# A two-layer mamba and mixture-of-experts kernel: GpSimd no longer adds pairs of states, TensorE sums both states of every unit, and the order of work is re-made

## The chip, the cores and the metric

One core of one Trainium2 chip. The time is the device's time of one execution in microseconds, the median of several runs of the same program. The engines of the core are TensorE (PE; PEld is its weight load), VectorE (DVE), ScalarE (ACT), GpSimd (POOL) and SyncE (SP, which issues most transfers).

## The reference

Eight sequences of 512 tokens of 256 channels go through four parts, each followed by a layer norm of input plus output. All is float32.

```python
# layer 0, mixer (mamba): 512 inner channels, 16 states, rank 16
x, z = in_proj(h);  x = silu(conv4(x) + conv_b)
dt, B, C = x_proj(x);  delta = softplus(dt_proj(dt) + b)
h = h * exp(delta * A) + delta * B * x;  y = sum over states (h * C)      # a scan over the tokens
out = out_proj((y + D * x) * silu(z))
# layer 0, experts: 16 experts of width 176, the best 4 of a token, and a shared one of width 704
# layer 1, mixer: h = h * sigmoid(A) + x * delta, 16 states, constant decay; sum, C_w, proj_out
# layer 1, experts: 8 experts of width 512, the best 2 of a token
```

## The kernel before

All five engines run written-out lists of work. `mixer_pieces` writes the pieces of the sixteen mixers one after the other in the order of `MIXERS` (m0, m1, m2, m3, m4, s0, m5, m6, s1, s2, m7, s3 to s7; m is the mamba mixer of a sequence, s the mixer of layer 1). Into the gaps between the units of one mixer it puts the output side of the mixer before (`out`, `ln`, `tr`, `rt`, `dsp`, and the scatters `sc`), the combines of experts' outputs (`cb`, by the table `COMBINES`), and the input side of the next mixer. `merged` interleaves these pieces with the expert steps (`f`, in the order of `F_STAGES`; a stage's last number is a count of empty steps ahead of it). It does so by a running cost of TensorE and VectorE from the tables `COST` and `SUB_COST`. `order_of` then moves some kinds of pieces of one engine a few places later (`LAG`). Each engine takes its list strictly in order; semaphores join them.

A mamba mixer has 32 units, each of one block of 128 channels and two of the 16 states. For one unit:

- GpSimd multiplies `u_buf` by two rows of B into one of the four slots of `ub` (L789, 128x1024), once TensorE has summed the unit that had this slot before (`reduced`).
- ScalarE makes the decays `da` in two PSUM banks (L875).
- VectorE scans each state (L1102) and multiplies it by its row of C back into `ub` (L1106), which raises `bank_free`.
- GpSimd adds the two states of the unit before (`add_pair`, L797), which raises `paired`.
- TensorE adds the sum into `y_ps` with the identity as weights (`sum_states`, L1346), four units to a bank; VectorE takes the bank (L1115, L1119, L1121).

A mixer of layer 1 has 16 units of two states; there TensorE has summed both states itself all along (L1354). GpSimd also issues the indirect transfers: `sc` sends each token to its experts' blocks (L831; four issues for a tile of 128 tokens in layer 0, two in layer 1), `cb` gathers the experts' outputs (L847), which VectorE weights and adds (L1247, four instructions a tile in layer 0). The layer norm of a mixer or a combine ends in four instructions of L1142. An expert step of layer 0 on TensorE is two transposes of the product before (L1475), two of tokens (L1483), two products into `gu_ps` (L1506) and two into `o_ps` (L1526); ScalarE makes the tanh (L897) and VectorE the gate product `h` (L1068, L1075). L1335 is the input projections, L1406 the output projection.

## Time and profile before

| | |
|---|---|
| median of 3 runs | 3310.15 us (3307.82 to 3314.1) |
| the profiled execution | 3312.49 us, its span 3310.7 us |
| busy: TensorE, VectorE, GpSimd, ScalarE | 77%, 69%, 50%, 34% |
| mean granted TensorE clock | 0.865 |

The profile is of one execution. Its span runs from the first to the last instruction; 1.8 us of the execution lie around it. Busy time of TensorE counts overlapping matmuls once. A float32 matmul leaves two records.

### The profile page before, as it was taken

To read this page: it belongs to the slowest core of one execution; us is meant where nothing else is said; L and a number is where in the kernel's file an instruction comes from. 1 tells how busy PE (TensorE), PEld (TensorE's weight loads), DVE (VectorE), ACT (ScalarE), POOL (GpSimd) and SP (SyncE) were. 2 spreads that over 40 slices of the span, in tenths; PEclk is the share of its full clock that TensorE was granted. 3 is DMA by queue.
4 is the path that set the end of the run, shared out by engine and by line. 5 is a ranking of instruction groups with operands and counts; after the bars stand their busy time and mean duration, and the time that the engine had idled before them with its cause. 6 is when DMAs were issued, how large, how long until landed. Compare 5 with 4: busy or idle time off the path is not lost.

```text
span 3310.7 us, 32790 instructions
## 1 busy us (share of the span) xinstructions
PE 2551.5 (77%) x8218; PEld 1418.8 (43%) x8218; DVE 2292.3 (69%) x3764; ACT 1125.2 (34%) x2224; POOL 1639.8 (50%) x1063
## 2 busy tenths in 40 slices
PE   3566788654877787788886898687898879788986
PEld 1124345333454634544453445444363434344544
DVE  6987888895898668887985377875537465556333
ACT  3342353432545223444430244441222232222222
POOL 4766455566566376556556146564405444334010
PEclk6667989777988989889998798998899898899898
DMA  4523455224565446756742366665465656468686
GB/s 177 194 84 127 142 184 170 93 64 152 195 192 196 140 150 224 248 170 207 239 144 102 132 205 235 213 220 192 169 215 175 234 197 235 153 226 279 208 292 218
DMA packets 318089, 611.97 MB, mean 185 GB/s; under 512 B 35280, under 2 KB 163408, under 8 KB 317648
## 3 DMA queue, kind: packets, MB, share of 16 engines
q1 hardware_dynamic: 299472, 559.53, 51.2%
q0 software_dynamic: 18432, 50.36, 4.4%
q8 instruction: 70, 1.15, 0.1%
q14 instruction: 115, 0.94, 0.1%
HBM read 509.08 MB, written 100.66 MB: 184 GB/s over the span
## 4 chain that ended last, share of the span: by engine, by line
PE 35%; DVE 19%; issue 12%; POOL 8%; DMA 3%; ACT 2%; SPq 0%; DVEq 0%; POOLq 0%; ACTq 0%
PE gu_ps L1506 10%; DVE da L1102 6%; PE o_ps L1526 5%; PE y_ps L1354 4%; POOL xs_dram L831 4%; PE mix L1335 3%; PE gu_ps L1499 3%; POOL ub L789 2%; DVE r L1247 2%; DVE ub L1106 2%; PE gu_ps L1475 2%; PE y_ps L1346 2%; POOL gat L847 2%; DVE tanh_f L1068 1%; PE o_ps L1519 1%
## 5 line engine op out<-in xcount | busy, mean ns | idle before, releaser
L789 POOL TENSOR_TENSOR ub<-u_buf,b_rows 128x1024 f32<-128x1024 f32 x256 | 605.4, 2367 | 500.7 <-PE y_ps L1346 493.4
L1506 PE MATMUL gu_ps<-gu_w,tx 128*128 128x352 f32 (+1 forms) x1604 | 719.2, 575 | 16.8 <-DMA gu_w<-gu_in 16.7
L1102 DVE TENSOR_TENSOR_SCAN da<-da,ub 128x512 f32<-128x512 f32 x512 | 625.9, 1222 | 104.2 <-POOL ub L789 65.7
L875 ACT ACTIVATE da<-delta,par 128x512 f32<-128x512 f32 x512 | 346.2, 690 | 442.9 <-DVE ub L1106 441.1
L1526 PE MATMUL o_ps<-dn_w,tx 88*128 88x256 f32 (+1 forms) x1604 | 444.2, 402 | 58.5 <-issue 56.7
L1346 PE MATMUL y_ps<-ub,par 128*128 128x512 f32 x512 | 316.8, 707 | 149.8 <-POOL ub L797 105.7
L1526 PEld LDWEIGHTS o_ps<-dn_w,tx 88*128 88x128 f32 (+1 forms) x1604 | 324.1, 204 | 245.8 <-issue 188.6
L904 ACT COPY tx<-gu_ps 128x512 f32<-128x512 f32 (+1 forms) x422 | 217.7, 516 | 598.8 <-PE gu_ps L1483 403.4
L797 POOL TENSOR_TENSOR ub<-ub 128x512 f32<-128x512 f32 x256 | 329.6, 1288 | 126.8 <-DVE ub L1106 126.7
L1068 DVE SCALAR_TENSOR_TENSOR tanh_f<-tanh_f,gu_ps 128x256 f32<-128x256 f32 (+1 forms) x497 | 187.2, 377 | 279.7 <-ACT tanh_f L897 278.6
L1506 PEld LDWEIGHTS gu_ps<-gu_w,tx 128*128 128x128 f32 x1604 | 300.2, 208 | 177.8 <-issue 121.7
L1106 DVE TENSOR_TENSOR ub<-da,c_rows 128x512 f32<-128x512 f32 x512 | 353.7, 691 | 17.6
L1475 PE MATMUL gu_ps<-par,h 128*88 128x128 f32 (+1 forms) x802 | 168.8, 294 | 251.9 <-DVE h L1075 251.5
L1099 DVE TENSOR_TENSOR_SCAN ub<-da,ub 128x512 f32<-128x512 f32 x256 | 296.3, 1203 | 63.2 <-POOL ub L789 51.4
L831 POOL DMA_INDIRECT xs_dram<-xg,slots x192 | 187.3, 976 | 292.3 <-DVE slots L1238 204.8
L847 POOL DMA_INDIRECT gat<-ys_dram,slots x192 | 184.9, 963 | 235.2 <-DMA ys_dram<-yo 154.2
L1354 PE MATMUL y_ps<-ub,par 128*16 128x512 f32 x512 | 258.1, 638 | 38.7 <-DVE ub L1099 38.7
L1475 PEld LDWEIGHTS gu_ps<-par,h 128*88 128x88 f32 (+1 forms) x802 | 93.2, 139 | 449.6 <-issue 432.6
L897 ACT ACTIVATE tanh_f<-gu_ps 128x256 f32<-128x256 f32 (+1 forms) x497 | 177.2, 357 | 284.8 <-PE gu_ps L1499 151.4
L1247 DVE SCALAR_TENSOR_TENSOR r<-gat,wts,r 128x256 f32<-128x256 f32 x192 | 164.2, 856 | 107.8 <-DMA gat<-ys_dram,slots 91.6
L1499 PE MATMUL gu_ps<-xgT,gu_w 128*128 128x256 f32 x768 | 202.3, 413 | 22.1 <-issue 11.1
L1346 PEld LDWEIGHTS y_ps<-ub,par 128*128 128x128 f32 x512 | 102.8, 219 | 260.3 <-POOL ub L797 117.6
(145 smaller groups left out, 2959.2 us busy)
## 6 DMA issues: line engine op xcount, KB each, us to landing
dn_w<-dn_in SPq DMA_DIRECT2D x401, 256.0 KB, 4.2
gu_w<-gu_in SPq DMA_DIRECT2D x198, 512.0 KB, 4.6
gu_w<-gu_in SPq DMA_DIRECT2D x203, 352.0 KB, 3.5
xs<-xs_dram SPq DMA_DIRECT2D x302, 128.0 KB, 3.8
ys_dram<-yo SPq DMA_DIRECT2D x302, 128.0 KB, 4.1
b_rows<-bc_dram SPq DMA_DIRECT2D x64, 512.0 KB, 6.5
c_rows<-bc_dram SPq DMA_DIRECT2D x64, 512.0 KB, 6.6
gu_w<-sgu_in SPq DMA_DIRECT2D x48, 512.0 KB, 4.8
```

Source lines behind the costliest of these rows:

```text
L789: nc.gpsimd.tensor_tensor(ub[:, v % UNIT_RING], src.to_broadcast([P, 2, L]), rows[what][:, slot], ALU.mult).then_inc(bx_done, 1)
L797: nc.gpsimd.tensor_tensor(x[:, 0], x[:, 0], x[:, 1], ALU.add).then_inc(paired, 1)
L831: nc.gpsimd.indirect_dma_start(xs_dram[layer][g % 2], bass.IndirectOffsetOnAxis(ap=slots[layer][:, g, at:at + 1], axis=0), xg[:, MIXER_NO[ ...
L875: nc.scalar.activation(da[j][:], delta[:, c], ACT.Exp, scale=neg_a[:, c, s:s + 1]).then_inc(da_done, 1)
L1102: link(nc.vector.tensor_tensor_scan(da[j][:], da[j][:], x, 0.0, ALU.mult, ALU.add))
L1106: nc.vector.tensor_tensor(x, da[j][:], rows["c"][:, slot, j], ALU.mult).then_inc(bank_free, 1)
L1346: nc.tensor.matmul(y_ps[:], ident, ub[:, v % UNIT_RING, 0], start=(k % 4 == 0), stop=(k % 4 == 3)).then_inc(reduced, 1)
L1354: nc.tensor.matmul(y_ps[0:NST, :], onecol[:, NST - 1 - st:2 * NST - 1 - st], ub[:, v % UNIT_RING, j], start=(k == 0 and j == 0), stop=(k = ...
L1475: last = nc.tensor.transpose(bank[0:n, j * P:(j + 1) * P], h[:, no % H_RING, j * n:(j + 1) * n], ident)
L1499: last = nc.tensor.matmul(bank[:, which * D:(which + 1) * D], w[:, lo:lo + P], xgT[:, k, s.n * D:(s.n + 1) * D], start=(k == 0), stop=(k = ...
L1506: last = nc.tensor.matmul(bank[:, 0:n], tx[:, (first - 2) % TX_RING, 1, k], w[:, k * n:(k + 1) * n], start=(k == 0), stop=(k == KD - 1))
L1526: last = nc.tensor.matmul(o_ps[:, 0:D], tx[0:rows_n, (i - 1) % TX_RING, 0, j], w[0:rows_n, j * D:(j + 1) * D], start=(s.first and j == 0), ...
```

## The change

`paired_on_gpsimd` is new and always false. So `add_pair` is called no more: GpSimd has 256 instructions fewer. `sum_states` waits for VectorE's `bank_free` in place of `paired`, and adds both states of a unit into `y_ps` by two products in place of one. `RED`, the count that GpSimd waits for ahead of a product, goes up by two for each unit. The tables that make the order change as well: some empty steps of `F_STAGES`, `COMBINES`, the places at which scatters, combines and the next mixer's input side are put, the planner's cost of `out`, and `LAG`.

```diff
@@ -76,12 +76,12 @@
 MIXERS = [("m", 0), ("m", 1), ("m", 2), ("m", 3), ("m", 4), ("s", 0), ("m", 5), ("m", 6), ("s", 1), ("s", 2), ("m", 7), ("s", 3), ("s", 4), ("s", 5), ("s", 6), ("s", 7)]
 
 F_STAGES = [
-    ("sh", 0, None, None, 5), ("f0", 0, None, None, 5), ("sh", 1, None, None, 5),
+    ("sh", 0, None, None, 5), ("f0", 0, None, None, 2), ("sh", 1, None, None, 5),
     ("sh", 2, None, None, 9), ("f0", 1, None, None, 3), ("sh", 3, None, None, 0),
     ("sh", 4, None, None, 5), ("f0", 2, None, None, 5), ("f1", 0, None, None, 0),
-    ("sh", 5, None, None, 0), ("sh", 6, None, None, 5), ("f0", 3, None, None, 5),
-    ("f1", 1, None, None, 5), ("sh", 7, None, None, 0), ("f0", 4, None, None, 0),
-    ("f1", 2, None, None, 0), ("f1", 3, None, None, 5), ("f1", 4, None, None, 5),
+    ("sh", 5, None, None, 2), ("sh", 6, None, None, 5), ("f0", 3, None, None, 5),
+    ("f1", 1, None, None, 9), ("sh", 7, None, None, 0), ("f0", 4, None, None, 0),
+    ("f1", 2, None, None, 3), ("f1", 3, None, None, 5), ("f1", 4, None, None, 5),
 ]
 
 Sub = namedtuple("Sub", "kind stage n q first last")
@@ -141,7 +141,7 @@
 
 
 
-COMBINES = {("m", 4): [(0, 0)], ("m", 5): [(0, 1)], ("m", 6): [(0, 2)], ("m", 7): [(0, 3)], ("s", 3): [(0, 4)], ("s", 4): [(0, 5)], ("s", 5): [(0, 6), (1, 1)], ("s", 6): [(0, 7)], ("s", 2): [(1, 0)], ("s", 7): [(1, 2), (1, 3), (1, 4)]}
+COMBINES = {("m", 4): [(0, 0)], ("s", 0): [(0, 1)], ("m", 5): [(0, 2)], ("s", 2): [(0, 3)], ("s", 3): [(0, 4)], ("s", 4): [(0, 5)], ("s", 5): [(0, 6), (1, 1)], ("s", 6): [(0, 7)], ("s", 1): [(1, 0)], ("s", 7): [(1, 2), (1, 3), (1, 4)]}
 
 
 def mixer_pieces():
@@ -169,15 +169,15 @@
             sent = [p for p in ps if p[0] == "sc"]
             at = 15 if kind == "m" else 2
             put([p for p in ps if p[0] != "sc"], 0, at)
-            put(sent, at, (16 if kind == "m" else 5) if MIXERS[i - 1][0] == "m" else at + 3)
-        put([p for layer, cb in COMBINES.get(mixer, ()) for p in combine(layer, cb)], 2 if kind == "m" else 3, 16 if kind == "m" else 13)
+            put(sent, at, (16 if kind == "m" else 3) if MIXERS[i - 1][0] == "m" else at + 3)
+        put([p for layer, cb in COMBINES.get(mixer, ()) for p in combine(layer, cb)], 3 if kind == "m" else 1, 18 if kind == "m" else 13)
         if i + 1 < len(MIXERS):
             nxt = MIXERS[i + 1]
             ps = front(nxt)
             if kind == "s":
                 put(ps, 0 if nxt[0] == "m" else 12, 13)
             elif nxt[0] == "s":
-                put(ps, 18, 29)
+                put(ps, 18, 31)
             else:
                 put(ps[:CB + 2], 20, 28)
                 put(ps[CB + 2:-2], 28, 33)
@@ -199,7 +199,7 @@
 
 
 COST = {"u": (3.22, 0.91), "su": (2.6, 1.38), "in": (3.56, 2.2), "xpj": (0.2, 3.6), "dt": (0.0, 0.9), "plus": (1.2, 0),
-        "z": (1.4, 1.38), "out": (0.8, 5.25), "tr": (0.1, 1.0), "ctr": (0.1, 1.0), "so": (1.4, 1.8), "xp": (0.1, 1.8),
+        "z": (1.4, 1.38), "out": (0.8, 3.15), "tr": (0.1, 1.0), "ctr": (0.1, 1.0), "so": (1.4, 1.8), "xp": (0.1, 1.8),
         "sdl": (1.0, 2.0), "cy": (0.8, 1.0), "ln": (2.21, 0), "rt": (2.56, 0.8), "dsp": (2.5, 0.3), "cb": (1.59, 0)}
 SUB_COST = {"sh": (1.0, 3.27), "f0": (0.55, 3.0), "f1": (1.01, 3.35), None: (0.0, 0.0)}
 
@@ -264,7 +264,7 @@
 ORDER = merged()
 
 
-LAG = {("DVE", "in"): 1, ("DVE", "cy"): 1, ("DVE", "cb"): 1, ("ACT", "rt"): 3, ("POOL", "uu"): 1, ("PE", "u"): 3, ("PE", "out"): 2, ("SP", "f"): 2, ("SP", "hid"): 2, ("SP", "cb"): 3, ("PE", "cb"): 1, ("DVE", "xp"): 1, ("SP", "u"): 3}
+LAG = {("DVE", "out"): 2, ("DVE", "rt"): 1, ("DVE", "ln"): 1, ("ACT", "rt"): 3, ("POOL", "sc"): 3, ("PE", "u"): 3, ("PE", "out"): 2, ("SP", "f"): 2, ("SP", "hid"): 2, ("SP", "cb"): 3, ("ACT", "xp"): 1, ("DVE", "xp"): 1, ("SP", "u"): 4}
 
 
 def order_of(engine):
@@ -275,6 +275,13 @@
 
 UNIT = {}
 PAIRED = {}
+
+
+def paired_on_gpsimd(b, k):
+
+    return False
+
+
 RED = {}
 MIX, BANK_Y, TURN, BANK_O, BLK = {}, {}, {}, {}, {}
 MAMBA_NO = {b: n for n, b in enumerate(b for k, b in MIXERS if k == "m")}
@@ -319,7 +326,7 @@
     for _k in range(UM if _kind == "m" else US):
         number(UNIT, (_kind, _b, _k))
         PAIRED[_kind, _b, _k] = _pair
-        if _kind == "m":
+        if _kind == "m" and paired_on_gpsimd(_b, _k):
             _pair, _sums = _pair + 1, _sums + 1
         else:
             _sums += 2
@@ -812,7 +819,7 @@
                         if k < n:
                             scan_input(kind, p[1], k)
                     k = p[2] - 1
-                    if 0 <= k < n and kind == "m":
+                    if 0 <= k < n and kind == "m" and paired_on_gpsimd(p[1], k):
                         add_pair(kind, p[1], k)
                 elif name == "sc":
                     layer, g, t = p[1:]
@@ -1342,9 +1349,14 @@
                 if kind == "m":
                     if k % 4 == 0:
                         pe.wait_ge(y_drained, BANK_Y["m", b, k // 4])
-                    pe.wait_ge(paired, PAIRED[kind, b, k] + 1)
-                    nc.tensor.matmul(y_ps[:], ident, ub[:, v % UNIT_RING, 0], start=(k % 4 == 0),
-                                     stop=(k % 4 == 3)).then_inc(reduced, 1)
+                    both = not paired_on_gpsimd(b, k)
+                    if both:
+                        pe.wait_ge(bank_free, units_scanned(v))
+                    else:
+                        pe.wait_ge(paired, PAIRED[kind, b, k] + 1)
+                    for j in range(1 + both):
+                        nc.tensor.matmul(y_ps[:], ident, ub[:, v % UNIT_RING, j], start=(k % 4 == 0 and j == 0),
+                                         stop=(k % 4 == 3 and j == both)).then_inc(reduced, 1)
                 else:
                     if k == 0:
                         pe.wait_ge(y_drained, BANK_Y["s", b])
```

The order on GpSimd in m3. Before, from a few units ahead of the scatters of group 1 (L831) to a few units behind them; L789 is a product for one unit, L797 the addition of the unit two before:

```order
L789 TENSOR_TENSOR ub<-u_buf,b_rows 128x1024
L797 TENSOR_TENSOR ub<-ub 128x512
L831 DMA xs_dram<-xg,slots 6016x256 x32
L789 TENSOR_TENSOR ub<-u_buf,b_rows 128x1024
L797 TENSOR_TENSOR ub<-ub 128x512
```

And now, at the same place (L796 is the product, L815 makes `u_buf`, L838 scatters):

```order
L815 TENSOR_TENSOR u_buf<-xc,delta 128x512
L796 TENSOR_TENSOR ub<-u_buf,b_rows 128x1024 x6
L838 DMA xs_dram<-xg,slots 6016x256 x24
L796 TENSOR_TENSOR ub<-u_buf,b_rows 128x1024
L838 DMA xs_dram<-xg,slots 6016x256 x8
L796 TENSOR_TENSOR ub<-u_buf,b_rows 128x1024 x14
```

The additions are gone, and one product stands between the 24th and the 25th scatter.

The order on GpSimd at the start of s0, where the scatters of group 2 stand. Before:

```order
L789 TENSOR_TENSOR ub<-x2T,b_rows 128x1024
L831 DMA xs_dram<-xg,slots 6016x256 x12
L789 TENSOR_TENSOR ub<-xp,b_rows 128x1024
L831 DMA xs_dram<-xg,slots 6016x256 x12
L789 TENSOR_TENSOR ub<-x2T,b_rows 128x1024
L831 DMA xs_dram<-xg,slots 6016x256 x8
L789 TENSOR_TENSOR ub<-xp,b_rows 128x1024
```

And now, with the gathers of the combine of sequence 1 (L854) that stood in m5:

```order
L796 TENSOR_TENSOR ub<-xp,b_rows 128x1024
L854 DMA gat<-ys_dram,slots 128x256 x4
L796 TENSOR_TENSOR ub<-x2T,b_rows 128x1024
L838 DMA xs_dram<-xg,slots 6016x256 x24
L854 DMA gat<-ys_dram,slots 128x256 x4
L838 DMA xs_dram<-xg,slots 6016x256 x8
L796 TENSOR_TENSOR ub<-xp,b_rows 128x1024
L854 DMA gat<-ys_dram,slots 128x256 x4
L796 TENSOR_TENSOR ub<-x2T,b_rows 128x1024
L854 DMA gat<-ys_dram,slots 128x256 x4
L796 TENSOR_TENSOR ub<-xp,b_rows 128x1024
```

The two products that stood between the scatters stand behind them, and four gathers stand among the scatters.

The order on TensorE in the middle of m4, where expert steps of layer 0 stand between the sums. Before:

```order
L1526 MATMUL o_ps<-dn_w,tx 128x256 x2
L1346 MATMUL y_ps<-ub,par 128x512
L1361 MATMUL mix<-par,xg 128x128 x4
L1475 MATMUL gu_ps<-par,h 88x128 x2
L1483 MATMUL gu_ps<-par,xs 128x128 x2
L1506 MATMUL gu_ps<-gu_w,tx 128x352 x2
L1526 MATMUL o_ps<-dn_w,tx 128x256 x2
```

And now (L1358 is the sum, L1373 the transposes of `xg`, the others as before, 12 lines lower):

```order
L1538 MATMUL o_ps<-dn_w,tx 128x256 x2
L1358 MATMUL y_ps<-ub,par 128x512 x2
L1373 MATMUL mix<-par,xg 128x128 x4
L1487 MATMUL gu_ps<-par,h 88x128 x2
L1495 MATMUL gu_ps<-par,xs 128x128 x2
L1518 MATMUL gu_ps<-gu_w,tx 128x352 x2
L1538 MATMUL o_ps<-dn_w,tx 128x256 x2
```

The second product of each unit stands right behind the first; the expert steps around it are the same. Steps that do work, by mixer, before and now: m4 38 and 40, s0 18 and 22, m5 46 and 46, m6 40 and 36, s1 13 and 18, s2 21 and 20, m7 43 and 37, s3 17 and 19.

## Rows read from the trace of the kernel before

**Rows 1.** The page: busy time by engine, and the granted clock in 40 slices

```profile
...
PE 2551.5 (77%) x8218; PEld 1418.8 (43%) x8218; DVE 2292.3 (69%) x3764; ACT 1125.2 (34%) x2224; POOL 1639.8 (50%) x1063
...
PEclk6667989777988989889998798998899898899898
```

**Rows 2.** Busy time by stage; columns: stretch, its length, PE, PEld, DVE, ACT, POOL, clock

```profile
...
439.00:652.00 213.00, 156.51 (x509) 94.46 (x507) 180.64 (x265) 88.59 (x162) 116.63 (x67) 0.86 0.44 140
895.00:1108.00 213.00, 169.12 (x619) 109.50 (x618) 188.26 (x289) 97.04 (x199) 136.14 (x84) 0.90 0.64 205
1108.00:1245.00 137.00, 111.13 (x353) 61.92 (x352) 85.60 (x150) 27.53 (x48) 68.96 (x48) 0.88 0.34 120
1245.00:1509.00 264.00, 209.61 (x741) 126.33 (x740) 223.36 (x340) 119.39 (x241) 146.95 (x93) 0.89 0.65 210
1509.00:1726.00 217.00, 177.96 (x610) 105.60 (x609) 193.71 (x296) 91.83 (x184) 133.66 (x83) 0.95 0.61 203
...
1993.00:2240.00 247.00, 191.80 (x656) 112.01 (x655) 198.79 (x312) 104.25 (x217) 151.84 (x100) 0.90 0.66 221
```

**Rows 3.** Groups of TensorE's instructions by form, 895 to 1108 us (m4)

```profile
...
L1475 PE MATMUL gu_ps<-par,h 128*88 128x128 f32 x66 | 13.8, 293 | 26.8 <-DVE h L1075 26.8
```

**Rows 4.** The page's costliest groups: busy us, mean ns, idle before, releaser

```profile
...
L789 POOL TENSOR_TENSOR ub<-u_buf,b_rows 128x1024 f32<-128x1024 f32 x256 | 605.4, 2367 | 500.7 <-PE y_ps L1346 493.4
...
L1102 DVE TENSOR_TENSOR_SCAN da<-da,ub 128x512 f32<-128x512 f32 x512 | 625.9, 1222 | 104.2 <-POOL ub L789 65.7
...
L1346 PE MATMUL y_ps<-ub,par 128*128 128x512 f32 x512 | 316.8, 707 | 149.8 <-POOL ub L797 105.7
...
L797 POOL TENSOR_TENSOR ub<-ub 128x512 f32<-128x512 f32 x256 | 329.6, 1288 | 126.8 <-DVE ub L1106 126.7
```

**Rows 5.** VectorE's groups in m4, then in m6; last, L1247 over the run (min/median/max)

```profile
...
L1247 DVE SCALAR_TENSOR_TENSOR r<-gat,wts,r 128x256 f32<-128x256 f32 x16 | 14.9, 929 | 0.4
...
L1142 DVE TENSOR_SCALAR xg<-xg,mv,rstd 128x256 f32<-128x256 f32 x4 | 6.3, 1633 | 0.0
...
L1247 DVE SCALAR_TENSOR_TENSOR r<-gat,wts,r 128x256 f32<-128x256 f32 x16 | 13.0, 814 | 0.4
L1142 DVE TENSOR_SCALAR xg<-xg,mv,rstd 128x256 f32<-128x256 f32 x4 | 5.4, 1396 | 0.0
...
L1142 DVE TENSOR_SCALAR r<-r,mv,rstd 128x256 f32<-128x256 f32 x4 | 1.4, 410 | 0.0
...
L1247 DVE SCALAR_TENSOR_TENSOR r<-gat,wts,r x192: 458/485/7522, 923.5 to 3301.7; 128x256 f32<-128x256 f32 x192
```

**Rows 6.** TensorE in order of time in m4, 905 to 926 us

```profile
...
906.25 1.02 PE L1346 MATMUL y_ps<-ub,par 128*128 128x512 f32 x2
907.11 0.38 PE L1475 MATMUL gu_ps<-par,h 128*88 128x128 f32 x2
...
922.88 0.38 PE L1475 MATMUL gu_ps<-par,h 128*88 128x128 f32 x2
...
925.37 0.39 PE L1475 MATMUL gu_ps<-par,h 128*88 128x128 f32 x2
```

**Rows 7.** GpSimd in m3 in order of time; then VectorE's waits for products

```profile
...
743.82 1.01 POOL L831 DMA_INDIRECT xs_dram<-xg,slots  x1
...
783.07 0.96 POOL L831 DMA_INDIRECT xs_dram<-xg,slots  x1 [0.30 <-issue]
...
DVE da L1102 <- POOL ub L789: 65.7, 5, 34.3
```

**Rows 8.** GpSimd in s0 in order of time: first scatter, fourth product behind it

```profile
...
1154.01 1.03 POOL L831 DMA_INDIRECT xs_dram<-xg,slots  x1 [44.94 <-DVE slots L1238]
...
1203.65 2.34 POOL L789 TENSOR_TENSOR ub<-x2T,b_rows 128x1024 f32<-128x1024 f32 x1
```

**Rows 9.** Waits of VectorE for TensorE: us in total, times, longest

```profile
...
DVE front_t L1051 <- PE mix L1335: 28.8, 10, 10.0
DVE xg L1291 <- PE mix L1406: 28.8, 11, 3.8
```

## The prediction, made before the changed kernel ran

> **What bounds the kernel now.** I read the page first. TensorE is busy 77% of the span, VectorE 69%, GpSimd 50%, and TensorE's granted clock moves between 0.6 and 0.9 [rows 1]. No engine is full, so I cut the span where VectorE's first scan of each mixer starts and asked for each stretch. The reader should see two kinds of stage [rows 2]. In a mamba stage VectorE is the fullest: 180.6 of 213 us in m2 (439 to 652), 188.3 of 213 in m4 (895 to 1108), 223.4 of 264 in m5, 193.7 of 217 in m6. TensorE is idle there for 56.5, 43.9, 54.4 and 39.0 us, and 26.8 of the 43.9 us in m4 are spent waiting for VectorE's gate product [rows 3]. In an s stage (s0 is 1108 to 1245) VectorE is idle for 51 us and TensorE for 26: these are held by the order of short steps and by the scatters, not by one engine. The third of the span behind m7 has no mamba units, so the first part of the change doesn't touch it. So the sum is made by stage: work taken off VectorE counts in m1 to m7, work added to TensorE counts only as far as its idle time there doesn't take it.
>
> **The pair additions leave GpSimd.** 256 additions of 1.288 us are 329.6 us of GpSimd [rows 4]. GpSimd waits for TensorE's sums before many products, so its own time is not what is won. What is won is on VectorE. A product and an addition stand back to back on GpSimd, and some VectorE instructions take far longer while they run: in m4 the 16 weighted additions of a combine take 929 ns each against a median of 485 over the run, and the four normalizations of `xg` 1633 ns against 410 for those of `r` in m6 [rows 5]. That is 16 x 0.44 + 4 x 1.22 = 12.0 us in m4, and by the same rows 16 x 0.33 + 4 x 0.99 = 9.2 us in m6. Only two groups are in this, and the routing's small instructions lose time too, so I take 12 us for each of seven stages, 84 us. The additions are 329.6 of the 935 us that products and additions take together, 35%, so 84 x 0.35 = 29, taken as **-30**. Bounds: 0 if the VectorE instruction just meets the next product instead, -42 if half of the waits go because two GpSimd instructions no longer follow each other.
>
> The Trainium skill (SBUF — State Buffer, "Who interferes with whom") says that VectorE with two SBUF inputs contends with a GpSimd instruction that reads SBUF, and that whoever issues first holds the ports for the whole instruction. The trace agrees on the kinds: the slow groups read two SBUF tensors or run from SBUF to SBUF, while the scans from PSUM don't vary. If one wait could outlast only one GpSimd instruction, an addition's share would be at most 1.3 us a wait, which leaves the sum near -30.
>
> **TensorE adds both states.** 256 more products with the identity. Two records of one stand 0.86 us before the next instruction at full clock (906.25 to 907.11) [rows 6]; over the run its busy time is 316.8 / 256 = 1.24 us, clock and overlap included [rows 4]. So a mamba stage gets 32 x 0.86 = 27.5 us, at most 32 x 1.24 = 39.7. The new rows stand right behind the old ones, two in place of one, at the same place between the expert matmuls. m0 to m3 have 56 us and more of idle TensorE and take it: +1 each. In m4 43.9 idle become about 43.9 - 27.5 - 2 expert steps x 2.49 us (922.88 to 925.37 [rows 6]) = 11, which is less than the 26.8 us that it waits for VectorE now. The two engines hand each other tiles step by step, so I expect stalls of VectorE there: +8 in m4, +6 in m5 (27 left), +6 in m6 (39.0 - 27.5 + 4 x 2.49 = 21 left), +2 in m7 (43 left, six steps fewer). Together **+26**. Nothing shows this coupling before; the bounds are 0 (all of it in idle time) and the +90 of the second rival.
>
> **Scatters later on GpSimd.** In m3 32 scatter issues stand in one piece, 743.82 to 783.07, so 1.27 us each, and the product for the next unit behind them; VectorE waits 34.3 us for it. Five such waits are 65.7 us [rows 7]. Now 24 issues, one product, 8 issues: VectorE gets one unit inside the block (two scans of 1.22 us [rows 4] and the two products behind them, about 4 us), and one addition of 1.29 no longer stands ahead of it: -5. m1 gets 8, a product, 8: -4. m7 gets 2, 6, 4 and 4 with products between: -5. **-14**; bounds -8 and -20.
>
> **Combines moved from mamba stages to s stages.** Combine 0/1 moves from m5 to s0, 0/2 from m6 to m5, 0/3 from m7 to s2, 1/0 from s2 to s1. So m6 and m7 lose one each and m5 keeps one. In m6 it holds VectorE 13.0 us for the additions and 1.4 for `r`'s normalization [rows 5]; the statistics are about as much as the latter, and 2 us are counted above: 14 each, **-28**; bounds -10 (TensorE sets these stages) and -35. In s0 GpSimd pays: before, 12 issues, a product, 12, a product, 8, and the fourth product from the block's start (1154.01) begins at 1203.65 [rows 8]. Now all 32 issues and 4 gathers come first, 36 x 1.27 = 46 us, then a product, 4 gathers, a product, 4 gathers, a product (each pair 7.4 us), so the fourth begins near 1154 + 46 + 2 x 7.4 + 2.4 = 1217: 13 us later. Behind it the old stage waited on TensorE anyway, so I take +8. s1 has gathers of two issues: +6; s2 gets the larger of two combines: +3. **+17**; bounds +5 and +52 (13 in each of s0, s1, s3 and s5).
>
> **The other lags.** VectorE now takes `out` two places and `rt` and `ln` one place later, `in` and `cy` no longer one later. It waits 28.8 us for `out` and 28.8 us for the convolutions' input [rows 9]: one should shrink, the other grow. I take **-8**, bounds -28 and +28. The longer gaps ahead of expert stages hold no work.
>
> **Sum**: -30 + 26 - 14 - 28 + 17 - 8 = -37. The profiled execution took 3312.5 us (span 3310.7), 2.3 above the median of the runs, 3310.15. So 3275.5 for such an execution and **3273** for the median.
>
> **Rivals.** *VectorE keeps the pace and nothing couples* (0.15): the 26 stays in idle time and the waits behind GpSimd halve (-42, 12 more): 3273 - 38 = 3235. For it: 39 to 56 us of idle TensorE in every mamba stage [rows 2]. The Trainium skill (TensorE: Matmul & The Clock Gate, "What's actually happening") has the clock follow how busy TensorE was of late; by that a fuller TensorE would run faster too, and the stages agree loosely (0.86 in m2, 0.95 in m6).
>
> *TensorE becomes the bound in m4 to m7* (0.25), the one that ends on the other side. Its waits for the gate product can't be filled, because the next expert step needs it. Then the whole 4 x 27.5 = 110 us, less 8 expert steps moved out (20), lengthen these stages by 90 instead of 22, and VectorE's gains there (4 x 4.3 and 28, together 45) are worth nothing: 3273 + 68 + 45 = 3386. Half of that is 3330, which I take as its time. It decides from 37 us beyond the forecast. For it: 11 us of room in m4, and a planner that still counts 0.91 us of TensorE for a unit that now takes 1.72. Against: the planner counts 3.0 for an expert step that takes 2.49, and m6 and m7 hand 10 steps to other stages.
>
> *The blocks in the s stages cost all they can* (0.10): +52 in place of +17 gives 3308, no change. For it: VectorE starved in s0 already. Against: half of the s stage behind the block waits on TensorE.
>
> **How the numbers follow.** The forecast's mechanism has 0.50, with a range of its own of 3240 to 3305. The range over all is 3225 to 3345: it takes in the first rival's time, and the second up to a little over its half. Faster by more than 0.2% (6.6 us, about what a measurement of this kernel can tell from no change): 0.47 of the forecast's 0.50, all of the first rival's 0.15, 0.03 of the last, 0.65. Within: 0.08. Slower: 0.27, nearly all from the second rival.
>
> **What would show it.** Right: in m4 and m6 `xg`'s normalization and the combine additions nearer 410 and 485 ns; m6 and m7 10 us or more shorter; the wait in m3 split in two, near 30 us together; s0 some 8 us longer; TensorE near 2800 us busy; GpSimd near 1310. Wrong: VectorE's waits for the tanh or for `y_ps` growing by more than 8 us a stage in m4 to m7; m6 as long as before; s0 and s1 more than 13 us longer each.

## The result, and the profile after

The changed kernel takes 3202.67 us, the median of 3 runs (3194.03 to 3204.09), against 3310.15: a ratio of 0.9666, with a 95% interval of 0.9636 to 0.9697. That is 107 us less. The forecast was 3273 us, 37 less, with a range that ended at 3225. The direction was right and the size was a third of what came.

The page of the profile after, its busy times, the granted clock, and the groups that answer to [rows 1, 4]:

```profile
...
PE 2654.2 (83%) x8730; PEld 1474.3 (46%) x8730; DVE 2237.3 (70%) x3764; ACT 1125.5 (35%) x2226; POOL 1323.2 (41%) x807
...
PEclk7888998987999889999997899999889898899998
...
L796 POOL TENSOR_TENSOR ub<-u_buf,b_rows 128x1024 f32<-128x1024 f32 x256 | 604.6, 2369 | 800.2 <-PE y_ps L1358 785.8
...
L1358 PE MATMUL y_ps<-ub,par 128*128 128x512 f32 x1024 | 519.0, 636 | 88.4 <-DVE y L1122 64.6
```

GpSimd lost its additions and nothing else (1639.8 to 1323.2 us). TensorE's sums left 519.0 us of records where they had left 316.8, yet TensorE as a whole is only 103 us busier, as its mean granted clock went from 0.865 to 0.911 and nearly all its other groups got shorter: the expert products into `gu_ps` from 719.2 us to 682.5.

The stages after, cut in the same way (m2, m4, s0, m5, m6, s1, m7, s5), for [rows 2]; the columns are the same:

```profile
...
423.00:625.00 202.00, 172.70 (x572) 102.52 (x570) 177.25 (x264) 87.77 (x162) 76.46 (x35) 0.93 0.45 148
859.00:1070.00 211.00, 188.70 (x705) 120.30 (x704) 184.34 (x293) 98.02 (x201) 97.43 (x54) 0.97 0.63 209
1070.00:1235.00 165.00, 126.08 (x425) 72.64 (x424) 106.86 (x190) 37.41 (x69) 85.65 (x63) 0.87 0.45 150
1235.00:1475.00 240.00, 213.57 (x784) 126.31 (x784) 207.03 (x339) 118.68 (x242) 103.83 (x61) 0.99 0.72 234
1475.00:1667.00 192.00, 180.56 (x625) 107.95 (x624) 167.94 (x257) 82.05 (x162) 81.56 (x38) 1.00 0.57 188
1667.00:1821.00 154.00, 107.06 (x347) 59.06 (x346) 81.51 (x151) 22.98 (x47) 72.55 (x54) 0.83 0.36 122
1958.00:2177.00 219.00, 188.65 (x638) 106.31 (x638) 172.11 (x272) 94.10 (x193) 96.48 (x54) 0.95 0.64 211
2500.00:2651.00 151.00, 134.88 (x451) 68.95 (x450) 88.49 (x188) 48.14 (x110) 80.19 (x58) 0.91 0.72 252
```

TensorE in m6 is now busy for 180.6 of 192 us at full clock. The lengths of all stages, in us, from VectorE's first scan of a mixer to that of the next one, in profiled executions of five kernels that the text comes to below (m0 is counted from the start of the span; s7 ends with its last scan, and "end" is what follows):

| | m0 | m1 | m2 | m3 | m4 | s0 | m5 | m6 | s1 | s2 | m7 | s3 | s4 | s5 | s6 | s7 | end |
|---|---|---|---|---|---|---|---|---|---|---|---|---|---|---|---|---|---|
| before | 208 | 231 | 213 | 243 | 213 | 137 | 264 | 216 | 122 | 145 | 247 | 140 | 191 | 170 | 134 | 185 | 249 |
| sums only | 211 | 223 | 214 | 237 | 210 | 137 | 258 | 220 | 122 | 143 | 239 | 138 | 191 | 170 | 134 | 186 | 247 |
| order only | 209 | 219 | 205 | 238 | 217 | 163 | 251 | 189 | 152 | 137 | 220 | 139 | 183 | 153 | 121 | 177 | 246 |
| changed | 209 | 214 | 202 | 234 | 211 | 165 | 240 | 192 | 154 | 137 | 219 | 140 | 183 | 151 | 125 | 177 | 240 |
| old places | 211 | 213 | 202 | 234 | 214 | 176 | 248 | 194 | 151 | 141 | 221 | 146 | 188 | 167 | 134 | 182 | 246 |

Three things stand in it. The mamba stages m0 to m7 are 113 us shorter. s0, s1 and s2 are 50 us longer together. And from s3 to the end, where no unit is a mamba unit, 55 us are gone, for which the forecast had no term of its own. The sum is 118 us and not 107, because the profiled execution of the changed kernel was its fastest (3194.03 us). Stages in which two kernels have the same order still differ by up to 4 us between profiled executions, and s7 and the end together by up to 9: smaller differences in the text below show nothing by themselves.

VectorE's waits after: what it waited for, us in total, times, longest. They answer to [rows 7, 9] and to three rows of before that the forecast did not use, which stand below them. L1109 is the scan of a mamba unit and L1106 that of a unit of layer 1 (L1102 and L1099 before):

```profile
...
DVE tanh_f L1075 <- ACT tanh_f L904: 294.3, 132, 12.6
...
DVE ub L1106 <- POOL ub L796: 58.9, 7, 25.2
DVE da L1109 <- POOL ub L796: 53.6, 7, 26.2
...
DVE r L1254 <- DMA gat<-ys_dram,slots: 34.9, 12, 10.6
...
DVE front_t L1058 <- PE mix L1342: 26.3, 12, 4.8
...
DVE xg L1298 <- PE mix L1418: 18.3, 7, 3.8
```

```profile
...
DVE tanh_f L1068 <- ACT tanh_f L897: 278.6, 123, 12.4
DVE r L1247 <- DMA gat<-ys_dram,slots: 91.6, 18, 16.2
...
DVE ub L1099 <- POOL ub L789: 51.4, 10, 15.1
```

VectorE's wait for the landing of gathers fell from 91.6 to 34.9 us. That is the largest fall of any of its waits; the one for the tanh grew by 15.7. In the other direction TensorE waited 251.5 us for VectorE's gate product before and 109.8 after (L1475 and L1487 in the same list for TensorE). A part of that is only idle time that now holds the second product: with the order of before and a product more for each unit it is 187.6 us, in a kernel that is slower.

### The profile page after: what moved, and what is told of

It reads as the page before. It is cut to its first block, busy times and chain, and to the rows that moved or that the text cites. A ratio compares the mean times of both kernels' runs of the same rounds, so it can differ in the third digit from the quotient of the medians.

```text
span 3192.2 us, 33562 instructions
## 1 busy us (share of the span) xinstructions
PE 2654.2 (83%) x8730; PEld 1474.3 (46%) x8730; DVE 2237.3 (70%) x3764; ACT 1125.5 (35%) x2226; POOL 1323.2 (41%) x807
## 4 chain that ended last, share of the span: by engine, by line
PE 44%; DVE 16%; issue 8%; POOL 6%; DMA 3%; ACT 2%; SPq 0%; DVEq 0%; ACTq 0%; POOLq 0%
PE gu_ps L1518 12%; PE o_ps L1538 7%; PE y_ps L1366 5%; PE y_ps L1358 5%; DVE da L1109 4%; POOL xs_dram L838 4%; PE mix L1342 3%; PE gu_ps L1487 2%; DVE ub L1106 2%; PE gu_ps L1511 2%; DVE r L1254 2%; PE mix L1472 2%; POOL ub L796 1%; PE gu_ps L1495 1%; DVE ub L1113 1%
## 5 line engine op out<-in xcount | busy, mean ns | idle before, releaser
L796 POOL TENSOR_TENSOR ub<-u_buf,b_rows 128x1024 f32<-128x1024 f32 x256 | 604.6, 2369 | 800.2 <-PE y_ps L1358 785.8
L1518 PE MATMUL gu_ps<-gu_w,tx 128*128 128x352 f32 (+1 forms) x1604 | 682.5, 550 | 15.2 <-DMA gu_w<-gu_in 15.1
L1109 DVE TENSOR_TENSOR_SCAN da<-da,ub 128x512 f32<-128x512 f32 x512 | 625.9, 1222 | 91.8 <-POOL ub L796 53.6
L1358 PE MATMUL y_ps<-ub,par 128*128 128x512 f32 x1024 | 519.0, 636 | 88.4 <-DVE y L1122 64.6
L1538 PE MATMUL o_ps<-dn_w,tx 88*128 88x256 f32 (+1 forms) x1604 | 428.8, 391 | 31.5 <-issue 26.9
L1538 PEld LDWEIGHTS o_ps<-dn_w,tx 88*128 88x128 f32 (+1 forms) x1604 | 311.7, 196 | 203.1 <-issue 139.3
L1075 DVE SCALAR_TENSOR_TENSOR tanh_f<-tanh_f,gu_ps 128x256 f32<-128x256 f32 (+1 forms) x497 | 187.6, 377 | 295.8 <-ACT tanh_f L904 294.3
L1518 PEld LDWEIGHTS gu_ps<-gu_w,tx 128*128 128x128 f32 x1604 | 285.7, 198 | 165.5 <-issue 106.8
L1106 DVE TENSOR_TENSOR_SCAN ub<-da,ub 128x512 f32<-128x512 f32 x256 | 296.2, 1203 | 70.6 <-POOL ub L796 58.9
L1358 PEld LDWEIGHTS y_ps<-ub,par 128*128 128x128 f32 x1024 | 201.3, 203 | 311.7 <-issue 206.2
L838 POOL DMA_INDIRECT xs_dram<-xg,slots x192 | 188.1, 980 | 275.6 <-DVE slots L1245 188.2
L854 POOL DMA_INDIRECT gat<-ys_dram,slots x192 | 186.3, 970 | 223.2 <-DMA ys_dram<-yo 138.0
L1487 PE MATMUL gu_ps<-par,h 128*88 128x128 f32 (+1 forms) x802 | 163.2, 286 | 110.0 <-DVE h L1082 109.8
L1487 PEld LDWEIGHTS gu_ps<-par,h 128*88 128x88 f32 (+1 forms) x802 | 94.5, 136 | 292.4 <-issue 273.6
L897 ACT COPY yo<-o_ps 128x256 f32<-128x256 f32 x302 | 111.7, 370 | 284.5 <-PE o_ps L1538 263.7
L1082 DVE TENSOR_TENSOR h<-tanh_f,gu_ps 128x256 f32<-128x256 f32 (+1 forms) x497 | 192.1, 386 | 22.7 <-PE o_ps L1531 4.8
L1511 PE MATMUL gu_ps<-xgT,gu_w 128*128 128x256 f32 x768 | 191.5, 397 | 17.9 <-DMA gu_w<-sgu_in 9.7
```

Source lines behind the costliest of these rows:

```text
L796: nc.gpsimd.tensor_tensor(ub[:, v % UNIT_RING], src.to_broadcast([P, 2, L]), rows[what][:, slot], ALU.mult).then_inc(bx_done, 1)
L838: nc.gpsimd.indirect_dma_start(xs_dram[layer][g % 2], bass.IndirectOffsetOnAxis(ap=slots[layer][:, g, at:at + 1], axis=0), xg[:, MIXER_NO[ ...
L1106: nc.vector.tensor_tensor_scan(x, da[j][:, s:s + 1].to_broadcast([P, L]), x, 0.0, ALU.mult, ALU.add).then_inc(bank_free, 1)
L1109: link(nc.vector.tensor_tensor_scan(da[j][:], da[j][:], x, 0.0, ALU.mult, ALU.add))
L1358: nc.tensor.matmul(y_ps[:], ident, ub[:, v % UNIT_RING, j], start=(k % 4 == 0 and j == 0), stop=(k % 4 == 3 and j == both)).then_inc(reduc ...
L1487: last = nc.tensor.transpose(bank[0:n, j * P:(j + 1) * P], h[:, no % H_RING, j * n:(j + 1) * n], ident)
```

## The experiments

The kernels were timed in groups, each group with its own runs of the kernel before, whose median was 3310.0 to 3311.9 us.

### The two halves of the change

The sums alone: the changed kernel with all order tables of before, which is before with this edit (written here without the switch `paired_on_gpsimd`, which is false in it) and without the calls of `add_pair`.

```diff
-                    pe.wait_ge(paired, PAIRED[kind, b, k] + 1)
-                    nc.tensor.matmul(y_ps[:], ident, ub[:, v % UNIT_RING, 0], start=(k % 4 == 0),
-                                     stop=(k % 4 == 3)).then_inc(reduced, 1)
+                    pe.wait_ge(bank_free, units_scanned(v))
+                    for j in range(2):
+                        nc.tensor.matmul(y_ps[:], ident, ub[:, v % UNIT_RING, j], start=(k % 4 == 0 and j == 0),
+                                         stop=(k % 4 == 3 and j == 1)).then_inc(reduced, 1)
```

> The order tables of before, with the new sums alone: GpSimd adds nothing, TensorE sums both states. Theory 1 (the sums carry most of the 107 us won): about 3230 us. Theory 2 (the re-made order carries most): 3280 to 3295 us. The forecast's own terms for this part, -30 for VectorE and +26 for TensorE, give 3306.

Measured: 3292.81 us against 3311.16, ratio 0.9948 (0.9924 to 0.9971), so -18.

The order alone, in the changed kernel:

```diff
 def paired_on_gpsimd(b, k):
-    return False
+    return True
```

> The new order tables, with the additions still on GpSimd and one product on TensorE. Theory 1: 3280 to 3295 us, s0 and s1 longer, m6 and m7 shorter. Theory 2: about 3230 us. The forecast's terms for this part, -14 - 28 + 17 - 8, give 3277. If the two parts add up, the two differences from before sum to -107.

Measured: 3220.53 us, ratio 0.9718 (0.9670 to 0.9765), so -91. Theory 2 holds. The halves sum to -109, and the change is -107: they add up. The forecast had -4 for the sums and -33 for the order. The first is 14 short, the second 58 short.

### The sums: relief of GpSimd and load of TensorE apart

A second product with weights of zero in the kernel before:

```diff
+            nc.gpsimd.memset(zero_w[:], 0.0)
...
+            pe.wait_ge(prep_pool, 1)
...
                     pe.wait_ge(paired, PAIRED[kind, b, k] + 1)
-                    nc.tensor.matmul(y_ps[:], ident, ub[:, v % UNIT_RING, 0], start=(k % 4 == 0),
-                                     stop=(k % 4 == 3)).then_inc(reduced, 1)
+                    nc.tensor.matmul(y_ps[:], ident, ub[:, v % UNIT_RING, 0], start=(k % 4 == 0), stop=False)
+                    nc.tensor.matmul(y_ps[:], zero_w[:], ub[:, v % UNIT_RING, 1], start=False,
+                                     stop=(k % 4 == 3)).then_inc(reduced, 1)
```

> Before, with the additions on GpSimd, and a second product of each mamba unit on TensorE with weights of zero, so that the result stays. It has TensorE's added load and none of GpSimd's relief. The forecast's theory (the load couples into VectorE): +26 us or more, 3336. Rival (the load lies in idle time and raises the granted clock): within 5 us of before, or below it, with a mean clock of 0.89 or more.

Measured: 3340.9 us, ratio 1.0093 (1.0065 to 1.0121), so +30. The groups of its sums (busy us, mean ns, idle before), and its span with the mean granted clock:

```profile
...
L1356 PE MATMUL y_ps<-ub,par 128*128 128x512 f32 x512 | 295.5, 661 | 139.8 <-POOL ub L806 100.6 <-DVE y L1124 35.1 <-DVE y L1130 4.1
...
L1357 PE MATMUL y_ps<-ub,zero_w 128*128 128x512 f32 x512 | 282.4, 635 | 0.0
```

```profile
core 0: 3340.2 us, clock 0.899
```

The clock rose to 0.899 as the rival said. The added records cover 282.4 us, and TensorE was busy 2701.8 us, 150 more: its other records got shorter with the clock (those into `y_ps` that were there before from 707 to 661 ns), and some of the new ones overlap with others. The load still cost 30 us. So the higher clock gave back a part of the busy time, and 30 us of the run stayed.

Neither the addition nor the second product (`add_pair` is not called):

```diff
-                    pe.wait_ge(paired, PAIRED[kind, b, k] + 1)
+                    pe.wait_ge(bank_free, units_scanned(v))
                     nc.tensor.matmul(y_ps[:], ident, ub[:, v % UNIT_RING, 0], start=(k % 4 == 0),
                                      stop=(k % 4 == 3)).then_inc(reduced, 1)
```

> Before, without the additions on GpSimd and with one product on TensorE; it leaves the second state of each pair out of the sum, so it computes less than the reference. It has GpSimd's relief and none of TensorE's load. The forecast's theory: -30 us, 3280, and the sums-only kernel 26 us above it. Rival (TensorE's load costs nothing): the two are within 6 us of one another.

This kernel leaves the second state of each pair out of the sum. Measured: 3270.81 us, ratio 0.9887 (0.9842 to 0.9932), so -40. The sums-only kernel is 22 us above it. So the relief is -40, the load +22 to +30 by the two pairs, and the sum of both -18 or -10. The forecast's theory stands, with the relief 10 us too small. m5 of this kernel, the stage with the most lost time before [rows 2] (its columns):

```profile
...
1219.00:1471.00 252.00, 207.11 (x741) 125.46 (x740) 210.72 (x340) 118.61 (x241) 106.70 (x62) 0.91 0.67 221
```

VectorE is busy 211 us there where it was 223.4, with the same instructions, and the stage is 252 us long instead of 264. The gain of the stage is as large as what VectorE's instructions got shorter. The two numbers lie within 2.5 us of each other in every stage from m1 to m5 and in m7; in m6 VectorE is 4 us less busy and the stage is not shorter. This kernel also lets TensorE's sum begin without the addition, which could free a slot of `ub` for GpSimd earlier. VectorE did not gain by that: its waits for products ahead of all scans are 118.6 us (62.0 and 56.6) against 117.1 before (65.7 and 51.4).

Which instructions got shorter is seen in m4. The combine additions (929 ns before) and the normalization of `xg` (1633 ns before) [rows 5] in this kernel, 877 to 1082 us:

```profile
...
L1254 DVE SCALAR_TENSOR_TENSOR r<-gat,wts,r 128x256 f32<-128x256 f32 x16 | 14.8, 922 | 0.4
L1149 DVE TENSOR_SCALAR xg<-xg,mv,rstd 128x256 f32<-128x256 f32 x4 | 1.4, 406 | 0.0
```

The additions of the combine did not move, and the normalization lost all of its excess. Over the run the 64 normalizations fell from 715 to 473 ns (15 us) and the 192 combine additions from 856 to 838 (3 us; those of m5 fell from 1421 to 946, while others rose), and the rest of VectorE's 44 us lies in many small groups, the routing's above all. Before, the first of the four normalizations in m4 took 5.3 of their 6.3 us: it began at 941.55, while GpSimd was in a product, and ended only when an addition, a product and an addition had followed without a gap.

```profile
...
939.64 2.36 POOL L789 TENSOR_TENSOR ub<-u_buf,b_rows 128x1024 f32<-128x1024 f32 x1
941.94 1.27 POOL L797 TENSOR_TENSOR ub<-ub 128x512 f32<-128x512 f32 x1
943.16 2.35 POOL L789 TENSOR_TENSOR ub<-u_buf,b_rows 128x1024 f32<-128x1024 f32 x1
945.46 1.27 POOL L797 TENSOR_TENSOR ub<-ub 128x512 f32<-128x512 f32 x1
```

```profile
...
941.55 6.30 DVE L1142 TENSOR_SCALAR xg<-xg,mv,rstd 128x256 f32<-128x256 f32 x4
```

So one instruction of VectorE can wait through a whole row of GpSimd's, and not only through the one that runs.

The same load in the new order, by leaving the second product out of the changed kernel (the switch around the wait and the count of `reduced` follow; not shown):

```diff
                     pe.wait_ge(bank_free, units_scanned(v))
-                    for j in range(1 + both):
-                        nc.tensor.matmul(y_ps[:], ident, ub[:, v % UNIT_RING, j], start=(k % 4 == 0 and j == 0),
-                                         stop=(k % 4 == 3 and j == both)).then_inc(reduced, 1)
+                    nc.tensor.matmul(y_ps[:], ident, ub[:, v % UNIT_RING, 0], start=(k % 4 == 0),
+                                     stop=(k % 4 == 3)).then_inc(reduced, 1)
```

> The changed kernel with one product for each mamba unit; it leaves the second state of each pair out of the sum, so it computes less than the reference. Its distance from the changed kernel is the price of TensorE's added products in the new order. In the old order that price was 22 us (sums only against one state) or 30 (zero product against before): 3173 to 3181 us if it is the same here, within 8 us of the changed kernel if the new order made room for it.

Measured: 3179.02 us, ratio 0.9597 (0.9569 to 0.9624), 24 us below the changed kernel by their medians, in the range of the old order's 22 to 30. So the new order made no room for the second product as a whole; it won elsewhere. In this pair and in that of the sums-only kernel the product has its real weights, so the price is not one of zeros alone.

### The order, one table at a time

Each undoes one table in the changed kernel (3202.67 us). First the lags of before:

```diff
-LAG = {("DVE", "out"): 2, ("DVE", "rt"): 1, ("DVE", "ln"): 1, ("ACT", "rt"): 3, ("POOL", "sc"): 3, ("PE", "u"): 3, ("PE", "out"): 2, ("SP", "f"): 2, ("SP", "hid"): 2, ("SP", "cb"): 3, ("ACT", "xp"): 1, ("DVE", "xp"): 1, ("SP", "u"): 4}
+LAG = {("DVE", "in"): 1, ("DVE", "cy"): 1, ("DVE", "cb"): 1, ("ACT", "rt"): 3, ("POOL", "uu"): 1, ("PE", "u"): 3, ("PE", "out"): 2, ("SP", "f"): 2, ("SP", "hid"): 2, ("SP", "cb"): 3, ("PE", "cb"): 1, ("DVE", "xp"): 1, ("SP", "u"): 3}
```

> The changed kernel with the lags of before; all other tables new. Theory L (the lags carry most of what the order wins, since m1 to m3 and s4 to s7, to which no combine moved, are 26 and 47 us shorter in the order-only kernel): about 3265 to 3275 us, with m1 to m3 and s4 to s7 as long as in the sums-only kernel. Theory C (moved combines and their places carry it): 3215 us or less. The forecast gave the lags -8: 3211.

Measured: 3220.93 us, ratio 0.9717 (0.9698 to 0.9735): +18. Theory L is wrong, and theory C's limit of 3215 is passed by 6: m2 is 8 us longer, m4 5, m6 7, and from s3 to the end 4. The table holds more than the forecast's "other lags". With `("POOL", "sc")` back at nothing, the 32 scatters of m3 stand in one piece again, and VectorE's longest wait for a product, 26.2 us in the changed kernel, is nearly that of before (34.3):

```profile
...
DVE da L1109 <- POOL ub L796: 60.0, 8, 33.0
```

So this run undoes the splitting of the scatters in m1 and m3 too, for which the forecast had a term of its own.

The combines in the mixers and at the places of before:

```diff
-COMBINES = {... ("s", 0): [(0, 1)], ("m", 5): [(0, 2)], ("s", 2): [(0, 3)], ... ("s", 1): [(1, 0)], ...}
+COMBINES = {... ("m", 5): [(0, 1)], ("m", 6): [(0, 2)], ("m", 7): [(0, 3)], ... ("s", 2): [(1, 0)], ...}
-        put(... combine(layer, cb)], 3 if kind == "m" else 1, 18 if kind == "m" else 13)
+        put(... combine(layer, cb)], 2 if kind == "m" else 3, 16 if kind == "m" else 13)
```

> The changed kernel with the combines in the mixers and at the places of before. Theory C: 3250 us or more. Theory L: about 3220 us, m5 to m7 some 60 us longer together and s0 and s1 some 50 shorter. The forecast's terms (-28 and +17) give 3214.

Measured: 3270.71 us, ratio 0.9881 (0.9857 to 0.9904): +68, as theory C said. The combines carry most of the order's gain. But its stages say that it is not what I had thought: m5, m6 and m7 were 69 us longer, s0 and s1 57 shorter, and s3 to the end 48 longer, where the mixers of no combine had changed. That left the last number of the edit, the place inside the mixer.

The empty steps of before (gaps), and the planner's old cost of `out`:

```diff
-    ("sh", 0, None, None, 5), ("f0", 0, None, None, 2), ("sh", 1, None, None, 5),
+    ("sh", 0, None, None, 5), ("f0", 0, None, None, 5), ("sh", 1, None, None, 5),
...
-        "z": (1.4, 1.38), "out": (0.8, 3.15), ...
+        "z": (1.4, 1.38), "out": (0.8, 5.25), ...
```

(The first kernel has the first edit, with the other three gaps; the second kernel has the second edit alone.)

> The changed kernel with the empty steps of before ahead of four expert stages. They hold no work, and no expert step changes its mixer before m7: both theories say within 10 us of the changed kernel, 3195 to 3213. If the gaps place the first steps of a stage behind their data, it is longer in m1, m6, m7 and s5.

> The changed kernel with the planner's cost of 5.25 us for the output projection's half. It moves two expert steps from m4 and two from m6 to s0 and s1. Both theories: within 10 us of the changed kernel; a third, that the balance of expert steps between mixers carries the gain, says 3230 or more.

Measured: 3212.72 us (0.9695, 0.9677 to 0.9713) and 3217.67 us (0.9716, 0.9700 to 0.9732): +10 and +15. The gaps lie at the end of the range expected for them. They hold no work, and still m1 is 6 us longer and s7 with the end 13 (up to 9 of that may be chance). That they work by shifting which expert step stands beside which unit is likely, and no run shows it. The cost of `out` came out above "within 10 us" and below the third theory's 3230: two expert steps more in each of s0 and s1, and two less in each of m4 and m6, cost 15 us and no more. m4 and m6 are themselves 5 and 6 us longer with those two steps fewer, which I can't explain. Undone one by one, the four tables give 18 + 68 + 10 + 15 = 111 us, against 90 for the order with the new sums (3292.81 to 3202.67), so they overlap by some 20. The new places of s mixers' scatters and of the input side of layer 1's mixers were in none of these runs.

### Mixers and places of the combines

The old places with the new mixers by this edit, and the new places with the old mixers by the other line of the edit before, the table `COMBINES`:

```diff
-        put(... combine(layer, cb)], 3 if kind == "m" else 1, 18 if kind == "m" else 13)
+        put(... combine(layer, cb)], 2 if kind == "m" else 3, 16 if kind == "m" else 13)
```

> The changed kernel with the new table of combines, but each combine put at the places of before in its mixer (in s mixers from the fourth unit on instead of the second). Undoing table and places together cost 68 us, 48 of it from s3 on, where no combine changed its mixer. Theory P (the places win in the s mixers, because the gathers are issued ahead of the scatters and VectorE no longer waits for their landing): 3245 to 3255 us, s5 16 longer, s7 and s6 6 to 9 longer, VectorE's waits for gathers in s5 back near 30 us. Theory M (the moved combines win): 3210 us or less.

> The changed kernel with the combines in the mixers of before at the new places. Theory P: 3215 to 3225 us, so the moved combines alone are worth 12 to 22. Theory M: 3255 us or more.

| combines | old places | new places |
|---|---|---|
| old mixers | 3270.7 | 3231.7 |
| new mixers | 3269.8 | 3202.7 |

Theory P holds for the places (-39 and -67), though both times fell outside its ranges, by 7 us with the old mixers and 15 with the new ones. The moved combines are worth nothing at the old places and -29 at the new ones. "Places" here are those in mamba mixers too (from the third unit to the fourth), and m4 and m5, the two that have a combine, are 3 and 8 us longer with the old places. With the old places VectorE waits for gathers as it did before:

```profile
...
DVE r L1254 <- DMA gat<-ys_dram,slots: 89.8, 20, 13.8
```

The mechanism can be read in s5. GpSimd of before in order of time: the first scatter, after a wait of 35.4 us for its slots, the product behind the sixth scatter, the first gather and the product behind twelve gathers:

```profile
...
2611.24 1.03 POOL L831 DMA_INDIRECT xs_dram<-xg,slots  x1 [35.44 <-DVE slots L1238]
...
2618.62 2.37 POOL L789 TENSOR_TENSOR ub<-xp,b_rows 128x1024 f32<-128x1024 f32 x1
...
2628.80 0.98 POOL L847 DMA_INDIRECT gat<-ys_dram,slots  x1 [0.30 <-issue]
...
2643.76 2.37 POOL L789 TENSOR_TENSOR ub<-x2T,b_rows 128x1024 f32<-128x1024 f32 x1
```

VectorE of before in the same stretch, the first, third and fourth tile of the combine of sequence 6:

```profile
...
2635.45 2.05 DVE L1247 SCALAR_TENSOR_TENSOR r<-gat,wts,r 128x256 f32<-128x256 f32 x4 [16.21 <-DMA gat<-ys_dram,slots]
...
2646.84 2.05 DVE L1247 SCALAR_TENSOR_TENSOR r<-gat,wts,r 128x256 f32<-128x256 f32 x4 [3.92 <-DMA gat<-ys_dram,slots]
...
2661.43 2.04 DVE L1247 SCALAR_TENSOR_TENSOR r<-gat,wts,r 128x256 f32<-128x256 f32 x4 [9.68 <-DMA gat<-ys_dram,slots]
```

The gathers need nothing of the slots of this group, but they stand behind the scatters that do. VectorE reaches the combine and waits 16.2, 3.9 and 9.7 us for rows that could have been fetched while GpSimd sat idle. All of the 91.6 us lie in s3, s5 and s7 with the end, the stages in which gathers stand behind scatters of the same stage; the 104 gathers of m4 to m7, s2, s4 and s6 have no scatter of their stage ahead of them, and VectorE never waited for one. The same tiles after, where two tiles' gathers are issued ahead of the scatters:

```profile
...
2547.02 2.05 DVE L1254 SCALAR_TENSOR_TENSOR r<-gat,wts,r 128x256 f32<-128x256 f32 x4 [0.53 <-DMA r<-r_dram]
...
2556.40 2.04 DVE L1254 SCALAR_TENSOR_TENSOR r<-gat,wts,r 128x256 f32<-128x256 f32 x4
2562.88 2.05 DVE L1254 SCALAR_TENSOR_TENSOR r<-gat,wts,r 128x256 f32<-128x256 f32 x4 [4.45 <-DMA gat<-ys_dram,slots]
```

Nothing of the 16.2 is left, s5 is 20 us shorter and s6 9. Then the same in the kernel before, with that one number changed:

```diff
-        put(... combine(layer, cb)], 2 if kind == "m" else 3, 16 if kind == "m" else 13)
+        put(... combine(layer, cb)], 2 if kind == "m" else 1, 16 if kind == "m" else 13)
```

> Before, with one number changed: combines of s mixers are put from the second unit on instead of the fourth. Theory P (gathers issued ahead of a scatter block that waits for its slots spare VectorE its waits for their landing): VectorE's wait for gathers falls from 91.6 to about 35 us and the time by 35 to 45 us, to 3270. Rival (the places win only together with the moved combines or the lags): 3300 us or more.

Measured: 3272.91 us, ratio 0.9878 (0.9855 to 0.9901): -38, and the wait for gathers fell to 33.5 us; theory P had said 3270 and 35. Its waits:

```profile
...
DVE tanh_f L1075 <- ACT tanh_f L904: 270.9, 127, 11.6
...
DVE r L1254 <- DMA gat<-ys_dram,slots: 33.5, 13, 10.5
```

s3 is 4 us shorter, s4 7, s5 17, s6 12 and the end 6. In s4 and s6 VectorE waited for no gather before either. In s6 10 us of its work went, 9 of which came back in s7 and the end, so that gain is mostly a shifted border; what shortened s4 is not shown. The edit moves VectorE's additions of the combine along with the gathers, and nothing was run with the gathers alone. s2 is 14 us longer: combine 1/0 stands there at the earlier place, and with combine 0/3 in s2 in its stead (the changed kernel) that loss isn't there. This is the larger part of why the moved combines pay only at the new places: of the 29 us, s2 has 17 by the stages of the four kernels of the table, and s0 has 11. What holds s2 with combine 1/0 I haven't found.

### Looking for a better version

All combines of s mixers from the first unit on:

```diff
-        put(... combine(layer, cb)], 3 if kind == "m" else 1, 18 if kind == "m" else 13)
+        put(... combine(layer, cb)], 3 if kind == "m" else 0, 18 if kind == "m" else 13)
```

> The changed kernel with the combines of s mixers put from the first unit on instead of the second. If earlier gathers are what wins, up to 10 us below the changed kernel, 3193; if the first places are already early enough, within 6 us of it; if VectorE or GpSimd then waits for the stores of the expert blocks ahead of the products, 3215 or more.

Measured: 3205.69 us, ratio 0.9668 (0.9642 to 0.9693), the same as the changed kernel. s4 is 11 us shorter, m5 12 longer and s5 9; the sum hides them.

The first combine of layer 1 in s2:

```diff
-... ("s", 2): [(0, 3)], ... ("s", 1): [(1, 0)], ...
+... ("s", 2): [(1, 0), (0, 3)], ...
```

> The changed kernel with the first combine of layer 1 in s2 beside combine 0/3 instead of in s1. s1 was 28 to 32 us longer than before with it. Theory Q (a combine inside the scatter block costs more than its work): s1 back to about 125 us, s2 15 longer, 3190 us in all. Rival (the seven expert steps that go with it cost as much anywhere): within 6 us of the changed kernel.

Measured: 3217.12 us, ratio 0.9705 (0.968 to 0.9729): +14. s1 is 28 us shorter and s2 39 longer. Theory Q is wrong, and so is its rival, which had "within 6 us": the combine and its seven expert steps cost more in s2, where TensorE was busy 90% of the stage in the changed kernel, than in s1, where it was busy 70%.

The first unit for the combines of s3, s4 and s7 alone:

```diff
-        put(... combine(layer, cb)], 3 if kind == "m" else 1, 18 if kind == "m" else 13)
+        put(... combine(layer, cb)], 3 if kind == "m" else 0 if b in (3, 4, 7) else 1, 18 if kind == "m" else 13)
```

> The changed kernel with the combines of s3, s4 and s7 put from their first unit on and the others as they are. In the kernel with all of them at the first unit s3, s4 and s7 were 2.5, 11.5 and 4.3 us shorter and m5 and s5 11.6 and 8.9 longer. If stages keep what they showed there: 3188 us. If a stage's gain is given back by the next one: within 6 us of the changed kernel.

Measured: 3188.13 us (3184.65 to 3192.15), ratio 0.9626 (0.9610 to 0.9642), 14.5 us below the changed kernel by their medians. The stages s4 and s5 of it, columns as in [rows 2]; s4 was 183 us long:

```profile
...
2319.00:2493.00 174.00, 160.59 (x572) 92.27 (x571) 90.96 (x176) 46.43 (x107) 52.96 (x33) 0.92 0.65 207
2493.00:2649.00 156.00, 136.07 (x452) 70.27 (x451) 93.24 (x187) 47.67 (x107) 75.52 (x57) 0.89 0.70 238
```

s4 is 8 us shorter, s3 and s7 3 and 5, and s5 is 6 longer. The time is that of the first expectation, 3188, by which stages keep what they showed; the stages themselves kept most of it, as s4 had shown 11.5 and s5 gave some back.

The pairs of m6 on GpSimd again, on top of it:

```diff
 def paired_on_gpsimd(b, k):
-    return False
+    return b == 6
```

> The kernel with places by mixer, and the pairs of m6 added on GpSimd again, as m6 has TensorE fullest (181 of 193 us) and was 3.6 us shorter with the pairs on GpSimd in the order-only kernel. If that is TensorE's load: 3 to 4 us below the kernel with places by mixer. If it was noise: the same.

Measured: 3185.43 us (3181.4 to 3188.56), ratio 0.9617 (0.9601 to 0.9633). m6 is 2.4 us shorter and the medians differ by 2.7, but the two intervals lie over one another: the fastest version here that computes the whole result, by an amount that isn't shown. It and the one before are faster than the changed kernel.

## Why the prediction was wrong, step by step

**What bounds the stages.** Right for the mamba stages: work off VectorE shortened them. Wrong in what it left out: "the third of the span behind m7 has no mamba units, so the first part of the change doesn't touch it" was true of the sums, and I then gave the order's change no term there either. Of the 118 us between the two profiled executions, 55 were won from s3 on.

**The pair additions, -30.** The kernel with one state and no additions gives -40, inside the bound of -42. The total was a third too small, and what it was made of was off by more. 7 of the 12 us of lost time in m4 were the combine additions, and these stayed at 922 ns when only the pair additions went; the normalization, 5 us, lost its excess as a whole (1633 to 406). So the loss did not go in proportion to GpSimd's busy time, the 35% that I took: these rows show it where an instruction of VectorE came upon GpSimd instructions without a gap between them. The prediction took one wait to outlast only one GpSimd instruction where it kept the sum near -30; the 5.3 us above outlast three and the rest of a fourth. The longest combine addition, 7.5 us [rows 5], stood beside three products of an s mixer one behind the other (2511.18 to 2518.10 us), with no pair addition near. In the changed kernel, where the order is new too, the same two groups in m4 are:

```profile
...
L1254 DVE SCALAR_TENSOR_TENSOR r<-gat,wts,r 128x256 f32<-128x256 f32 x16 | 12.8, 797 | 0.4
...
L1149 DVE TENSOR_SCALAR xg<-xg,mv,rstd 128x256 f32<-128x256 f32 x4 | 4.3, 1141 | 0.0
```

In m6 there is no combine now, and the normalization went from 1396 to 773:

```profile
...
L1149 DVE TENSOR_SCALAR xg<-xg,mv,rstd 128x256 f32<-128x256 f32 x4 | 2.9, 773 | 0.0
```

**TensorE's load, +26.** The sum was right: +30 alone in the old order, +22 and +24 by the kernels with one state. Its parts were right for m4 to m7, to which it gave 22 us: the zero product costs 17 there, and the other two pairs 14 and 22. To m0 to m3, which "take it" in idle time, it gave 4, and they cost 13 with the zero product, 9 in the pair of the old order and nothing in that of the new one. The rival that nothing couples is refuted by this, and so is the reading that a clock that follows load pays for it. The rule of the Trainium skill (TensorE: Matmul & The Clock Gate, "What's actually happening"), that the clock follows how busy TensorE was of late, stands: the granted clock rose from 0.865 to 0.899 with the zero product alone. TensorE's busy time came out lower for it than the 2800 us that the forecast named, at 2654.2.

**Scatters, -14, and the other lags, -8.** VectorE's waits for products ahead of the scans of mamba units are 53.6 us after 65.7 [rows 7], -12, but not by the steps that I gave: m7 has 9 of it, m1 3, and m3, for which I had 5, has 1: its one wait of 34.3 us is now two, 26.2 and 7.2. The waits ahead of the scans of layer 1 went from 51.4 to 58.9. The table of lags splits the scatters of m1 and m3 besides its other moves, so its run, -18, is to be set against a part of the -14 and the -8 together. Nothing was run with the scatters or with the other lags alone, and the size of each stays open. The other lags are only in part where I put them: of VectorE's waits for `out`, 28.8 us, 10.5 went (to 18.3), and those for the convolutions hardly moved (28.8 to 26.3). The largest stages of the run's difference are m2, m6 and m4.

**Moved combines, -28 in m6 and m7 and +17 in the s stages.** By the table of mixers and places they net -29 at the new places against the forecast's -11, and 0 at the old ones. Both sizes were off: from the new-places kernel with old mixers to the changed one, m6 and m7 lose 27 us each, m5 11 and s2 18, and s0 and s1 gain 29 and 31. I had counted the combine and not the six expert steps that went with it in each of m6 and m7 and the six and seven that came in s0 and s1. GpSimd's part was right: the fourth product begins 64.1 us after the first scatter, 14.4 later than the 49.6 us of before [rows 8]; forecast 13.

```profile
...
1116.32 1.03 POOL L838 DMA_INDIRECT xs_dram<-xg,slots  x1 [42.80 <-DVE slots L1245]
...
1162.82 2.36 POOL L796 TENSOR_TENSOR ub<-xp,b_rows 128x1024 f32<-128x1024 f32 x1
...
1180.40 2.35 POOL L796 TENSOR_TENSOR ub<-x2T,b_rows 128x1024 f32<-128x1024 f32 x1
```

**The step that failed.** "**Combines moved from mamba stages to s stages**" was costed from the table of mixers alone. The same edit moved every combine of an s mixer from the fourth unit to the second, past the scatter block on GpSimd, and I gave that nothing. It was worth -38 alone in the old kernel; in the new one, with the places in mamba mixers, -67. The row was there to be read: VectorE waited 91.6 us for the landing of gathers. It is the second row in the list of VectorE's waits, from which I took the 65.7 us three rows below. Two smaller terms were put at nothing as well: the gaps, said to "hold no work" (10 us), and the planner's cost of `out`, which was not costed (15 us). Of the 70 us between -37 and -107, these three have 63 by the smaller figure for the places; the relief of VectorE has 10 more. As the tables overlap by some 20 us, the parts don't add up to the 70 exactly. That the load's sum came out near is in part luck, as its parts in m0 to m3 did not.

**The rivals.** TensorE as the bound in m4 to m7 did not come: these stages are 2 to 28 us shorter, though m6 has TensorE busy 94% of the time now. The first rival was right in one half, that VectorE's waits behind GpSimd are worth about -42, and wrong in the other, that the load is free; its 3235 us is nearer to the result than the forecast, but by an order term that it shared and that was as wrong. s0 and s1 lost 27 and 32 us, more than twice the 13 each of the last rival, which was also the forecast's own sign of being wrong. The expert steps came with it: 4 and 5 more than before. s3 and s5, for which that rival had 13 each as well, lost nothing and gained 20.

## What to carry to other kernels

When a diff moves a kind of work within an in-order list, list for each engine what it is moved past, and read every wait of the consumers of that work before costing anything else; a gather that stands behind a scatter that waits for its indices is late by the rest of that wait, whoever needs it. Cost a moved piece with everything that the planner moves with it. Where an in-order engine gets more work at the same places of its list, its idle time in the stage is not the measure: 256 products of 0.86 us cost 22 to 30 us here, in the old order with 39 us or more idle in every mamba stage.

## What the runs showed of the hardware

The granted clock rose with TensorE's work at the same places: from 0.67 to 0.83 in m0 and from 0.865 to 0.899 over the kernel, when 256 products were added, and records that cover 282.4 us added 150 us of busy time. VectorE was 44 us less busy (2292.3 to 2248.7) with the same instructions when the additions on GpSimd were left out. An instruction of VectorE with both inputs in SBUF, or from SBUF to SBUF, can be long where GpSimd's follow each other without a gap: 5.3 us for a normalization that took 0.4 beside an idle GpSimd, and 7.5 us for a combine addition whose median is 0.49. An issue of an indirect transfer on GpSimd took about 1.0 us, and the next began 1.27 us after it.
